# Turned residual rows behind the loop built by their layers' own products

### What does this kernel compute?

```python
x = x + xattn(x, ctx)                          # the loop
a = softplus_attention(LN(x))                  # causal, 16 heads
x = x + a @ w_proj.T + b_proj
s = router(LN(x)); x = x + sum_e s_e * swiglu_e(LN(x))   # 8 experts and a shared one
x = x + softmax(LN(x) @ ctx.T) @ ctx           # cross attention, one head
x = x + encoder(LN(x))                         # attention, two norms, feed-forward
x = x + moe(LN(x))
```

### Which lines change?

For the SwiGLU, cross attention and encoder layers the turned, centred row is no longer made from `own`. The turned row of the layer before (`hT`, centred) is put into the bank by a product with the identity, and the layer's output product is added to it in turned form, with weights whose outputs are centred. The output weights of the projection, its bias and the nine SwiGLU output matrices are centred by GpSimd behind its last work in the loop. The cross attention's output is centred by a product of its row sums with -1/128. The variance comes from the squares of the turned row, summed over the partitions by a product with a column of 1/128. The rows themselves, and the mean that was taken off, are made once, in `e_rows`. The load of the SwiGLU output weights is issued ahead of the loop, into another place. One `turn` stands behind the cross attention's scores instead of ahead of them.

```diff
+        outputs_centred = W2[:, 640:2048].rearrange("p (e n) -> p e n", e=E + 3)
+        attended = W2[:, 640:896].rearrange("p (i n) -> p i n", i=2)
...
 TensorE
+            def mean_squares(name, which):
+                tl = start(name)
+                pe.wait_ge(squares, which)
+                full(mm(tl[:, 0:1], squared, mean_column))
...
-            keep_warm(2)
+            keep_warm(1)
+            pe.wait_ge(c_outputs, 1)
+            tl = start("f_hT")
+            mm(tl[:, 0:R], ident, hT[:, 0:R], True, False)
+            mm(tl[:, 0:R], bproj_centred[0:1, :], ones[0:1, 0:R], False, False)
             pe.wait_ge(read["a_oT"], 1)
-            full(mm(start("a_proj")[0:R, 0:P], t128[:, 0:R], wT[:, 3, :]))
-            keep_warm(2)
-            centred_turn("f_hT", own, "a_proj", LN_F)
+            full(mm(tl[:, 0:R], proj_centred, t128[:, 0:R], False, True))
...
             full(last)
+            mean_squares("f_var", LN_F)
...
-            tl = start("f_y")
+            tl = start("x_hT")
+            mm(tl[:, 0:R], ident, hT[:, 0:R], True, False)
...
-                    r = R * (e % 2)
-                    last = mm(tl[r:r + R, 0:P], W2[:, R * e:R * e + R], fwb[:, e, :], e < 2, e >= E - 1)
+                    last = mm(tl[:, 0:R], fwb[:, e, :], W2[:, R * e:R * e + R], False, e == E)
             full(last)
-            turn(3, 4)
-            centred_turn("x_hT", own, "f_y", LN_C)
...
                 for half_of_keys in range(2):
+                    if i == 0 and half_of_keys == 1:
+                        mean_squares("x_var", LN_C)
...
                 full(last)
+            turn(3, 4)
...
+            tl = start("e_hT")
+            mm(tl[:, 0:R], ident, hT[:, 0:R], True, False)
             turn(5, 6)
-            centred_turn("e_hT", own, "x_o1", LN_E)
+            pe.wait_ge(x_scales, 1)
+            for i in range(2):
+                pe.wait_ge(read[f"x_o{i}"], 1)
+                mm(tl[:, 0:R], attended[:, i, :], scaled_identity[:, i, 0, :], False, False)
+                last = mm(tl[:, 0:R], row_sums[:, i:i + 1].to_broadcast([P, P]), scaled_identity[:, i, 1, :], False, i == 1)
+            full(last)
...
-            full(mm(start("e_qk")[0:R, 0:2 * P], hT[:, 0:R], wT[:, 4:6, :].rearrange("p s c -> p (s c)")))
+            qk = start("e_qk")
+            mm(qk[0:R, 0:P], hT[:, 0:R], wT[:, 4, :])
+            mean_squares("e_var", LN_E)
+            full(mm(qk[0:R, P:2 * P], hT[:, 0:R], wT[:, 5, :]))
...
+            tl = start("e_rows")
+            mm(tl[0:R, 0:P], hT[:, 0:R], ident)
+            mm(tl[0:R, P:P + 1], t128[:, 0:R], output_means[:, E + 1:E + 2], True, False)
+            mm(tl[0:R, P:P + 1], ones[0:1, 0:R], output_means[0:1, E + 2:E + 3], False, False)
+            for e in range(E + 1):
+                mm(tl[0:R, P:P + 1], W2[:, R * e:R * e + R], output_means[:, e:e + 1], False, False)
+            for i in range(2):
+                last = mm(tl[0:R, P:P + 1], scaled_identity[:, i, 1, :], row_sums[:, i:i + 1], False, i == 1)
+            full(last)
             turn(6, 7)
-            keep_warm(2)
             turn(7, 8)
...
 ScalarE
+            for i in range(2):
+                act.activation(attended[:, i, :], filled(act, f"x_o{i}")[:, 0:P], ACT.Copy,
+                               accum_out=row_sums[:, i:i + 1]).then_inc(read[f"x_o{i}"], 1)
...
 VectorE
+            def squares_of_row():
+                both = hT[:, 0:R].unsqueeze(1).to_broadcast([P, 2, R])
+                dve.tensor_tensor(squared.rearrange("p (c q) -> p c q", c=2), both, both, ALU.mult).then_inc(squares, 1)
+            def variance(name):
+                dve.tensor_scalar(lve[:, :], filled(dve, name)[:, 0:1], EPS, None, ALU.add).then_inc(ln_var, 1)
...
-            tl = filled(dve, "a_proj")
-            done(dve.tensor_tensor(own, tl[0:R, 0:P], own, ALU.add), "a_proj")
-            statistics(LN_F, own)
             copy_out("f_hT", hT[:, 0:R], bank("f_hT")[:, 0:R])
-            other_half_of_rstd(LN_F)
+            squares_of_row()
             tl = filled(dve, "f_log")
             link(dve.tensor_reduce(st[:, 3:4], tl[:, 0:E], AX.X, ALU.max, negate=True))
+            variance("f_var")
+            dve.wait_ge(ln_rstd, LN_F + 1)
...
 GpSimd, behind its last work of the loop
+            pool.tensor_copy(proj_centred, wT[:, 3, :])
+            link(pool.tensor_copy(bproj_centred, bproj))
+            width, source = P // 2, outputs_centred
+            while width:
+                link(pool.tensor_tensor(halving[:, :, 0:width], source[:, :, 0:width], source[:, :, width:2 * width], ALU.add))
+                width, source = width // 2, halving
+            link(pool.tensor_scalar(output_means, halving[:, :, 0], -1.0 / P, None, ALU.mult))
+            pool.memset(mean_column, 1.0 / P)
+            pool.tensor_tensor(stacked, ident[:, 0:R], ident[:, R:P], ALU.add)
+            pool.tensor_tensor(outputs_centred, outputs_centred, output_means.unsqueeze(2).to_broadcast([P, E + 3, P]),
+                               ALU.add).then_inc(c_outputs, 1)
```

More of the change, by code:

```diff
@@ L174 @@
 ATTENTION_BANK = {"a_hT": 0, "a_q": 1, "a_k": KEY_BANK, "a_v": VALUE_BANK, "a_s0": 2, "a_s1": 3, "a_s2": 4, "a_s3": 0,
-                  "a_o": 1, "a_oT": 2, "a_proj": 3}
+                  "a_o": 1, "a_oT": 2, "f_hT": 3}
 TAIL_FILLS = (list(ATTENTION_BANK)
-              + ["f_hT", "f_log", "f_h0", "f_h1", "f_h2", "f_t0", "f_t1", "f_t2", "f_t3", "f_t4", "f_y"]
-              + ["x_hT", "x_s0", "x_s1", "x_p0", "x_p1", "x_p2", "x_o0", "x_o1"]
-              + ["e_hT", "e_qk", "e_value", "e_s0", "e_s1", "e_s2", "e_s3", "e_p0", "e_v", "e_p1", "e_p2", "e_o", "e_oT", "e_zT", "e_wo", "e_ff"]
+              + ["f_log", "f_var", "f_h0", "f_h1", "f_h2", "f_t0", "f_t1", "f_t2", "f_t3", "f_t4"]
+              + ["x_hT", "x_var", "x_s0", "x_s1", "x_p0", "x_p1", "x_p2", "x_o0", "x_o1"]
+              + ["e_hT", "e_var", "e_qk", "e_value", "e_rows", "e_s0", "e_s1", "e_s2", "e_s3", "e_p0", "e_v", "e_p1", "e_p2", "e_o", "e_oT", "e_zT", "e_wo", "e_ff"]
               + ["g_hT", "g_log", "g_h0", "g_h2", "g_h1", "g_t0", "g_t1", "g_t2", "g_t3", "g_t4", "g_y"])
@@ L182 @@
 LN_A, LN_F, LN_C, LN_E, LN_Z, LN_Z2, LN_G = range(7)
-DEFERRED = (LN_A, LN_F, LN_C, LN_E)
 def build(nc, A, out):
@@ L288, in build @@
         W0, W1, W2 = arena[:, 0:2048], arena[:, 2048:4096], arena[:, 4096:6144]
-        fwb = prob[:, :, :].rearrange("p s c -> p (s c)")[:, 0:(E + 1) * P].rearrange("p (e n) -> p e n", e=E + 1)
+        outputs_centred = W2[:, 640:2048].rearrange("p (e n) -> p e n", e=E + 3)
+        fwb, proj_centred, bproj_centred = outputs_centred[:, 0:E + 1, :], outputs_centred[:, E + 1, :], outputs_centred[:, E + 2, :]
+        halving = W0[:, 0:64 * (E + 3)].rearrange("p (e n) -> p e n", e=E + 3)
+        mean_column, output_means, row_sums = W0[:, 1152:1153], W0[:, 1153:1153 + E + 3], W0[:, 1164:1166]
+        stacked = W0[:, 1216:1216 + R]
+        squared = W0[:, 1280:1280 + P]
+        scaled_identity = W1[:, 1536:1536 + 4 * R].rearrange("p (i v q) -> p i v q", i=2, v=2)
+        attended = W2[:, 640:896].rearrange("p (i n) -> p i n", i=2)
         raw = wkT[:, :, :, :].rearrange("p c v d -> p (c v) d")
@@ L367, in build @@
         tail_full = sem("tail_full")
-        signalled = ["a_q", "a_k", "a_s0", "a_s1", "a_s2", "a_s3", "a_o", "f_log", "g_log", "x_s0", "x_s1", "e_s0", "e_s1", "e_s2", "e_s3"] + [f"{w}{i}" for w in ("f_h", "g_h") for i in range(4)]
+        signalled = ["f_var", "x_var", "e_var", "a_q", "a_k", "a_s0", "a_s1", "a_s2", "a_s3", "a_o", "f_log", "g_log", "x_s0", "x_s1", "e_s0", "e_s1", "e_s2", "e_s3"] + [f"{w}{i}" for w in ("f_h", "g_h") for i in range(4)]
         read = {name: sem(f"{name}_read") for name in TAIL_FILLS if name not in signalled}
@@ L383, in build @@
         x_all, x_weight = sem("x_smallest_negmax"), sem("x_quarter_weights")
+        d_outw = sem("swiglu_output_weights_loaded")
+        c_outputs = sem("output_weights_and_bias_centred")
+        squares = sem("turned_row_squared")
+        x_scales = sem("x_scaled_identities_ready")
         e_pad = sem("e_padding_zeroed")
@@ L396, in build @@
             freed.update({f"f_h{i}": (f_u, min(2 * i + 2, FU)), f"x_s{i}": (x_exp, i + 1)})
+        freed.update({"f_var": (ln_var, LN_F + 1), "x_var": (ln_var, LN_C + 1), "e_var": (ln_var, LN_E + 1)})
         def tile(k, i):
@@ L476, in bank_number @@
                 return ATTENTION_BANK[name]
-            return (TAIL_NUMBER[name] - TAIL_NUMBER["a_proj"] + ATTENTION_BANK["a_proj"]) % TB
+            return (TAIL_NUMBER[name] - TAIL_NUMBER["f_hT"] + ATTENTION_BANK["f_hT"]) % TB
         def bank(name):
@@ L523, in _ @@
             sp.dma_start(rawT, A["ctxT"]).then_inc(d_raw, 16)
+            mx_wait_done(sp, ("pair", 0, 3))
+            tl_wait_done(sp, setup_fill("wvo", 7))
+            sp.dma_start(fwb, A["swiglu_out"].rearrange("w p n -> p w n")).then_inc(d_outw, 16)
             for i in range(2):
@@ L528, in _ @@
```

(81 more changed lines are left out.)

### What did one profiled run look like?

One profiled execution on the slowest core, in us unless ns is written; L12 is line 12 of the kernel. 1 busy time (PEld: TensorE's weight loads), 2 busy tenths in 40 slices (PEclk: granted clock), 3 DMA queues, 4 the chain that ended last, 5 costly groups with the idle time before them and its releaser, 6 DMA issues.

```text
span 210.4 us, 3889 instructions; the slowest of 8 cores (208.2 to 210.4 us)
## 1 busy us (share of the span) xinstructions
PE 200.3 (95%) x1302; PEld 150.4 (72%) x1302; DVE 167.3 (80%) x455; ACT 147.6 (70%) x280; POOL 67.1 (32%) x90
## 2 busy tenths in 40 slices
PE   7899989999999999999999999999999989998993
PEld 2576758888787888787888788888775465765542
DVE  2889988588899799999799899899766556677572
ACT  3667638966789879999789799697836374156540
POOL 4144992698810465420556410000010200100300
PEclk9999999999999999999999999999999999979999
DMA  5999936000000000000390000000030000000000
GB/s 113 240 294 234 305 123 203 2 2 0 0 3 0 2 0 3 2 0 0 75 324 28 2 0 0 3 2 0 0 115 0 3 2 0 3 0 3 0 0 6
DMA packets 7234, 10.99 MB, mean 52 GB/s; under 512 B 784, under 2 KB 4656, under 8 KB 7088
## 3 DMA queue, kind: packets, MB, share of 16 engines
q1 hardware_dynamic: 6928, 10.64, 17.8%
q10 hardware_dynamic: 288, 0.11, 0.2%
HBM read 10.72 MB, written 0.03 MB: 51 GB/s over the span
## 4 chain that ended last, share of the span: by engine, by line
PE 81%; DVE 9%; issue 3%; ACT 2%; DMA 2%; POOL 2%; POOLq 0%; ACTq 0%; DVEq 0%
PE ps_s L541 28%; PE ps_o L541 24%; PE mx L541 21%; PE setup L541 3%; DMA cols<-in_cols 2%; DVE stats L1409 1%; DVE junk L1476 1%; POOL rstd L1809 1%; PE setup L599 1%; DVE mv L1415 1%; ACT L1216 1%; DVE Ql L1469 1%; DVE xf L1423 1%; POOL lrs L1897 1%; ACT arena L1312 0%
## 5 line engine op out<-in xcount | busy, mean ns | idle before, releaser
L1191 ACT ACTIVATE prob<-ps_s,maskb 128x512 f32<-128x512 f32 x68 | 46.9, 689 | 6.4 <-PE ps_s L541 5.3
L1197 ACT CAST probh<-prob 128x512 fp32r<-128x512 f32 x68 | 42.2, 620 | 10.2 <-PE ps_o L541 8.2
L1476 DVE CUSTOM_DVE_ANT_0 junk<-mx,maskrow 128x512 bf16<-128x512 f32 x64 | 41.5, 687 | 4.5 <-PE mx L541 4.4
L464 POOL TENSOR_TENSOR probl<-prob,probh 128x512 fp32r<-128x512 f32 x25 | 32.4, 1301 | 21.2 <-ACT probh L1197 21.2
L464 DVE TENSOR_TENSOR probl<-prob,probh 128x512 fp32r<-128x512 f32 x42 | 31.4, 751 | 2.2 <-ACT probh L1197 1.9
L541 PE MATMUL ps_s<-Ql,xTh 128*128 128x512 f32 x68 | 27.3, 402 | 0.0
L541 PE MATMUL mx<-xTh,Qh 128*128 128x512 f32 (+1 forms) x80 | 26.4, 391 | 0.6 <-DVE mxs L1476 0.2
L541 PE MATMUL ps_s<-Qh,xTl 128*128 128x512 f32 x68 | 26.9, 395 | 0.0
L541 PE MATMUL ps_s<-Qh,xTh 128*128 128x512 f32 x68 | 26.8, 394 | 0.0
L541 PE MATMUL ps_o<-probl,xh 128*128 128x512 f32 x63 | 25.5, 405 | 0.0
L541 PE MATMUL ps_o<-probh,xh 128*128 128x512 f32 x63 | 24.7, 393 | 0.0
(11 more groups left out here) (362 smaller groups left out, 357.7 us busy)
## 6 DMA issues: line engine op xcount, KB each, us to landing
w2q<-in_w SPq DMA_DIRECT2D x1, 1152.0 KB, 14.2
xf<-in_ctx SPq DMA_DIRECT2D x2, 512.0 KB, 6.8
xf<-in_ctxT SPq DMA_DIRECT2D x1, 1024.0 KB, 4.9
wkT<-in_ctx SPq DMA_DIRECT2D x1, 1024.0 KB, 5.2
wsq<-in_squares SPq DMA_DIRECT2D x1, 652.0 KB, 10.6
prob<-in_swiglu_out SPq DMA_DIRECT2D x1, 576.0 KB, 4.1
arena<-in_Wkv SPq DMA_DIRECT2D x1, 512.0 KB, 10.4
arena<-in_Wout SPq DMA_DIRECT2D x1, 512.0 KB, 12.1
```

The source lines that it names most:

```text
L464: eng.tensor_tensor(probl[:, n % 3, :], prob[:, n % 3, :], probh[:, n % 3, :].bitcast(F32), ALU.subtract).then_inc(s_pl[low_engine(n)], 1)
L1191: act.activation(prob[:, n % 3, :], ps_s[n % 2][:, :], ACT.Exp, bias=maskb[:, i:i + 1]).then_inc(s_exp, 1)
L1197: act.copy(probh[:, n % 3, :], prob[:, n % 3, :]).then_inc(s_ph, 1)
L1476: mx_done(dve.tensor_tensor_reduce(junk[:, MX_NUMBER[step] % MXB, :], mx[:, :], maskrow[:, 512 * c:512 * c + 512], 1.0, -3.0e38, ALU.add, ...
```

### What were the times without the change?

| | before |
|---|---|
| time, median of 3 | 213.73 us (212.22 to 213.87) |
| profiled execution | 212.15 us; span of the slowest core 210.4 us (cores 208.2 to 210.4) |
| busy: PE, DVE, ACT, POOL | 95%, 80%, 70%, 32% |
| chain that ended last | PE 81%, DVE 9%, issue 3%, ACT 2% |
| 122 to 134 us (12.00) | PE 12.00, DVE 11.63, ACT 11.05, POOL 0.00 busy |
| 164 to 172 us (8.00) | PE 7.69, DVE 4.50, ACT 5.06, POOL 1.47 busy |
| 172 to 181 us (9.00) | PE 8.37, DVE 6.28, ACT 3.63, POOL 0.54 busy |
| a `turn` of four blocks (w1T) at 171.66 us | PE 0.66, its copy by ACT 0.59 |
| a `turn` of bias at 180.20 us | PE 0.96 |
| low parts by DVE (L464) after 125 us | 18 of mean 686 ns |
| GpSimd | no work from 121.81 to 156.42 us |

### What was predicted before the run?

Behind the loop a chain of small steps between engines, no engine's throughput, was taken to set the time. Tail about 0.2 us sooner, 0.1 charged for GpSimd's contention: 213.4 us predicted, range 211.5 to 215.2.

### Faster or slower?

New time over old: 1.0476, so slower.

The kernel became slower. Against 212.99 us before it took 223.82 and 222.51 us; the ratio is 1.0476, 95% interval 1.037 to 1.0583, about 10.1 us.

The account below looks back on a forecast made before the run.

Parts of the forecast that it names:

- GpSimd's work: In the loop: centring, some 11 us, fits GpSimd's idle time from 122 us; contention with VectorE charged at 0.1 us.
- the tail at 0.2 us sooner: Behind the loop: with gains, losses and the new row products taken together, the tail ends about 0.2 us sooner.
- The strongest way to the other side: Loop: contention uses up VectorE's 0.37 us slack, TensorE waits, kernel takes 215.8 us; no own chance, slower by over 1% 0.15.
- The router's exponential: Behind the projection: reached at about 165.95 instead of 166.35, 0.4 us kept and 1.0 given back.
- the deviation's steps: Ahead of the router's exponential: squares 0.29, sum 0.4, epsilon 0.15, power 0.56, product 0.16, about 0.1 us per handover.
- The cross attention's exponential: Cross attention: maxima hide the deviation; 176.00 becomes about 175.3, 0.3 us more gained.
- The copy of w1: Cross attention: TensorE turns w1 behind the scores (0.66), then ScalarE copies it (0.59 us) ahead of its exponentials.
- The encoder: Encoder: nothing hides the deviation; bias fill of 0.96 first, keys' scaling 183.41 comes at about 183.25, 0.5 us lost again.
- The products for the rows: Tail: the new row products take about 1.5 us of TensorE for 0.85 of filler dropped.

### Why was the prediction wrong?

The forecast was 213.4 us in a range up to 215.2; the kernel took 222.5 to 223.8 us. There are two causes, and either alone leaves the range.

The larger is the new tail (the five layers behind the loop) together with the clock that goes with it. With GpSimd's centring of the output weights left out, the changed kernel still took 218.96 and 220.70 us, 7.5 more than the kernel before. Of that 3.5 us are its instructions (cores at full clock span 212.3 against 208.8). The rest is a granted clock of TensorE that falls on most cores: the slowest core spans 5.5 us more than a full-clock one, where it was 1.5 to 2.3 before. The other cause is that centring itself, beside VectorE in the last pass of the loop. Added to the kernel before, with the early load of the weights and its results unread, it made 217.15 us of 212.24; left out of the changed kernel, it brought cores at full clock from 216.1 to 212.3 us.

So three terms of the forecast failed: GpSimd's work at 0.1 us (3.8 at full clock), the tail at 0.2 us sooner (3.5 later), and the clock, which was in no term.

- **GpSimd's work was held to be nearly free, 0.1 us. This is the single term that was furthest off, and the first step that failed.** It rested on an average: VectorE's splits took 0.75 us over the run against 0.69 where GpSimd rests. The average hid that a few instructions pay nearly all of it: in the trace of the kernel before (core 5) the 42 splits have a median of 0.68 us, and three took 1.65 to 1.69, each beside a GpSimd instruction (rows below). And it came from GpSimd instructions of about 1.3 us, where the new ones are of up to 2.55 and, waiting in their turn for VectorE, 3.75 us. The loser is held until the other's instruction is over: a VectorE instruction of 0.29 us took 2.40, one of 0.68 took 2.08. VectorE was 97% busy with 0.37 us of slack, as the prediction said itself; TensorE then waited, and the tail began 3.8 us later. The amount of the work was off as well: it was put at 11 us, its 3136 columns at 1.30 us for 512 give 8.0, and it took 15. The rows of one such split, timeline of the kernel before, core 5:

```profile
56.23 1.29 POOL L464 TENSOR_TENSOR probl<-prob,probh 128x512 fp32r<-128x512 f32 x1
...
56.39 1.69 DVE L464 TENSOR_TENSOR probl<-prob,probh 128x512 fp32r<-128x512 f32 x1
```

- **The strongest way to the other side was this very contention, priced at 215.8 us.** The mechanism was right and the price too low: the centring alone made 217.15 us. The price also lay outside the stated range of 211.5 to 215.2, so the range left out a rival that had been thought through.
- **The tail was to end 0.2 us sooner.** On a core at full clock it ended 3.3 us later, counted from its first power. The next four points are its terms. (Of the 213.73 us measured before, 0.2 less and 0.1 more give 213.6 and not 213.4; that slip decides nothing.)
- **The router's exponential was to come 0.4 us sooner.** It came at 9.9 us behind the tail's first power in both kernels. From the projection's product on, the stretch did shrink, from 3.1 to 2.8 us, so the sum of the deviation's steps was about right. The product itself came 0.3 later: it began 0.50 us after its operand's copy instead of 0.20, because the product of the identity with the old row and that of the bias stand behind the filler, at 166.85 to 167.47 us.
- **The SwiGLU's output product was in no term.** In turned form it has 128 columns of weights to load for 64 columns of data: 18 passes took 2.17 us instead of 1.31, and the product of the turned old row starts 0.28 ahead of them. This term was missing from the sum: 1.1 us. The Trainium skill, page "TensorE: Matmul & The Clock Gate", section "LDWEIGHTS (loading the stationary operand)", says that a load's time goes by its columns, P / 1.2 ns. By that rule, as an estimate, 128 columns take 107 ns and 64 take 53; the trace agrees roughly, with 2.17 / 18 = 0.12 and 1.31 / 18 = 0.07 us per pass. That the loads bound these passes is argued and not tested by a run.
- **The cross attention's exponential was to gain 0.7 us in all; it lost 1.5.** Its scores still began 0.7 us sooner, so 2.2 were lost behind them. The copy of w1 ahead of it was seen, but not that it would hold the exponential for 1.0 us. What was not seen at all is that the sum of squares between the two halves of the scores ends their running side by side: 1.07 us for one half where both took 1.08. With the sum of squares behind both halves and the turn of w1 ahead of the scores, the stretch from the copied row to the exponential fell from 4.6 to 3.0 us. The Trainium skill, same page, section "Part 3: Packing small matmuls — row/col tiling", says that products in different tiles of the array run at the same time; these rows agree, 1.08 us for four against 1.07 for two.
- **The encoder was to give 0.5 us back.** It gave 0.9 up to the first scaling, because the power is awaited there as forecast, and 0.9 more up to its scores. The products for the rows took 2.0 us where 1.5 was forecast for 0.85 of filler dropped, and were put at next to no cost to the path. They had one: the scores' operands were there at 191.55 us, and TensorE, with the row products and two turns in its queue, began them at 192.49.
- **The clock was in no term.** The profile before shows it at 1.000 on seven cores. Its share is shown (a core at 1.000 spans 216.2 us and one at 0.962 spans 221.7); that it comes with the new tail is shown too, since the old tail behind the late loop (the kernel before with the centring added) keeps 0.995, and the new tail behind a loop of the old length (the changed kernel without the centring) has 0.986. Which of the new products brings it down is open. It is not the dropped filler alone: the kernel before without that filler had a mean clock of 0.990 and took the same time, and with seven products with zeros put back the changed kernel rose to 0.989 while its slowest core still spanned 221.0 us.

### What carries over to other kernels?

An engine's idle time is free only if it shares nothing with a busy one. Before work is put on an idle GpSimd, look at how busy VectorE is in that same stretch and how long the single new instructions are: a VectorE instruction can wait for the whole of one. And where two half-width products run side by side, a one-column product put between them cost here about what the second half takes alone; a group's time in the rows (four in 1.08 us) tells whether they run side by side.

When clocks differ between cores, compare cores at full clock first: there the centring (3.8 us) and the order of the scores (1.4) added up to the 5.2 of both together (with five products with zeros put back), where the times of whole kernels did not. Then ask separately what the clock takes: here the slowest core lay 5.0 us above a full-clock one, and 2.3 in the kernel before.

### What did the runs show of the hardware?

- GpSimd waits as well as VectorE. The second halving step, half as large as the first, took longer. Groups of GpSimd in the changed kernel, core 5, 121 to 138 us:

```profile
L1932 POOL TENSOR_TENSOR arena<-arena 128x352 f32<-128x352 f32 x1 | 3.8, 3752 | 0.1
L1937 POOL TENSOR_TENSOR arena<-arena 128x1408 f32<-128x1408 f32 x1 | 2.5, 2547 | 0.0
L1932 POOL TENSOR_TENSOR arena<-arena 128x704 f32<-128x704 f32 x1 | 1.8, 1768 | 0.1
```

- Not every instruction of VectorE is held. The statistics of 128 x 128 at 134.81 us, on core 5 of the changed kernel, took 0.29 us beside a GpSimd addition of 134.83 to 135.16 us, as long as in the kernel before, where GpSimd rests.
- A mean clock alone does not price a kernel. With less filler in the old tail the mean clock fell from 0.997 to 0.990 and the time did not change; there the slowest core spans 2.8 us more than a full-clock one. In the new tail with filler put back, at 0.989, it is 4.8. Cores with a mean clock of 0.984 span 1.6 us more than full-clock ones in the first (17 cores) and 2.5 in the second (8). Where the low clock falls may be the reason; no run varied it alone. In the changed kernel one core ran at 0.50, the lower of the two levels (1.2 GHz), from 190 to 200 us, in the encoder, where nearly all of the chain that ended last is TensorE's.
